# Cross-attention and a routed feed-forward layer on one core: shared expert in two portions, routing drain reordered, weight splits, warm-up matmuls and final sums moved

### What does this kernel compute?

```python
x = x + xattn(layernorm(x), ctx_1024, w_q, w_k, w_v, w_o)        # 16 heads, 77 keys per batch
xf = layernorm(x).reshape(2048, 256)
scores = sigmoid(xf @ gate_w.T)                                  # 8 experts
sel = top_k(scores + expert_bias, 2)                             # two experts per token
shared = (silu(xf @ sw1.T) * (xf @ sw3.T)) @ sw2.T               # every token
for each pair (token, expert e), s = the token's score for e:
    r = xf[token] * s
    out[token] += s * ((silu(r @ w1[e].T) * (r @ w3[e].T)) @ w2[e].T)
x = x + shared + out
```

### What does the change do?

- **Two portions.** Items 0 to 8 are shared tiles 0 to 8, items 9 to 47 the 39 list tiles, items 48 to 54 shared tiles 9 to 15. The high and low parts of a shared tile's input get buffers of their own (`HOME`; they reuse the keys' buffers once the scores are done) and are made early, in rounds 13 and 15 and beside steps 2, 3, 4, 13, 17, 21, 25, 48, 49 and 50.
- **Routing.** The groups are 4, 4, 2, 2, 2 and 2 tiles. A pair has its choice and masks in one round and its destinations in the next. POOL's scatters are issued at the end of a round: one tile in rounds 9 to 12, two tiles in rounds 13, 14 and 15, the rest behind the loop. The last two groups are written between the first steps in a new order, on all engines.
- **Second layernorm.** POOL computes only the scale and shift (`norm_scale`); ACT makes the rows with one activation, between its copy of the peaks and the exponentials. DVE finishes the statistics before it takes the maxima.
- **Weight splits.** Three parts per round in rounds 2 to 8, two in rounds 9 to 11, none later.
- **Smaller edits.** Seven matmuls on a constant tile before the first real one; gate logits one round later and ahead of `peaks`; `VALUE_SPLIT` 8 for 7; turned probabilities in banks 0, 2 and 3, so that half of the next scores can start earlier; a Silu on a dummy to load its table before it is needed.
- **Sums.** POOL adds the two routed rows of tiles 0 to 7; DVE adds them to the residual, from the last two steps on; SP, not ACT, issues the output DMAs.

```diff
-VALUE_SPLIT = 7
-SPLIT_FROM = 2
-SCATTER_LAG = 9
+VALUE_SPLIT = 8
+SPLIT_FROM, SPLIT_PARTS = 2, (3, 3, 3, 3, 3, 3, 3, 2, 2, 2)
+SCATTERS = {9: (0,), 10: (1,), 11: (2,), 12: (3,), 13: (4, 5), 14: (6, 7), 15: (8, 9)}
+SHARED_SPLIT = {13: (0, 1), 15: (2, 3)}
+SPLIT_BESIDE = {2: 6, 3: 7, 4: 8, 13: 9, 17: 10, 21: 11, 25: 12, 48: 13, 49: 14, 50: 15}
-GROUPS = ((0, 4), (4, 4), (8, 3), (11, 3), (14, 2))
-SUM_GROUPS = [(t, 2) for t in range(0, 14, 2)] + [(14, 1), (15, 1)]
+GROUPS = ((0, 4), (4, 4), (8, 2), (10, 2), (12, 2), (14, 2))
+EARLY = 9
+POOL_SUMS = 4
+SUM_GROUPS = ((0, 2), (2, 2), (4, 2), (6, 2), (8, 1), (9, 2), (11, 2), (13, 2), (15, 1))
+WARM_UP = 7
...
@@ POOL
+            def norm_scale(t):
+                pool.wait_ge(s["ln2_step"], 4 * (t + 1))
                 pool.tensor_tensor(rstd2[:, t:t + 1], ve2[:, t:t + 1], minus_half[:, :],
                                    ALU.pow).then_inc(s["rstd2_done"], 1)
-                pool.tensor_scalar(rows[:, slot * ROW:slot * ROW + DIM], resid[:, cols(t)],
-                                   mv2[:, 2 * t:2 * t + 1], rstd2[:, t:t + 1],
-                                   ALU.subtract, ALU.mult).then_inc(s["xn2_done"], 1)
+                pool.tensor_tensor(shift2[:, t:t + 1], minus_mean[:, t:t + 1], rstd2[:, t:t + 1],
+                                   ALU.mult).then_inc(s["rstd2_done"], 1)
...
             for i in range(TILES):
                 if live(i - 2):
-                    normed_rows(i - 2)
-                if i >= SCATTER_LAG:
-                    scatter(i - SCATTER_LAG)
-                low_parts(i)
+                    norm_scale(i - 2)
+                parts = parts_at(i)
+                for n in parts[:2]:
+                    low_part(n)
                 if live(i + 1):
                     query_scale(i + 1)
+                for n in parts[2:]:
+                    low_part(n)
+                for t in SCATTERS.get(i, ()):
+                    scatter(t)
+            norm_scale(TILES - 2)
+            scatter(10)
+            scatter(11)
+            norm_scale(TILES - 1)
+            scatter(12)
...
@@ ACT
+            def normed_rows(t):
+                act.wait_ge(s["rstd2_done"], 2 * t + 2)
+                need(act, scat[slot], 16 * TOPK * (t // ROW_BUFS))
+                act.activation(rows[:, slot * ROW:slot * ROW + DIM], resid[:, cols(t)], ACT.Identity,
+                               scale=rstd2[:, t:t + 1], bias=shift2[:, t:t + 1]).then_inc(s["xn2_done"], 1)
...
@@ DVE, the loop over tiles
                     residual(i - 2)
+                    residual_mean(i - 2)
+                    residual_variance(i - 2)
                 dve.wait_ge(s["s_ps"], i + 1)
                 dve.tensor_reduce(v3(row_max[:, :], 4)[:, :, 0:HEADS_PER_BANK], score_view, ...
...
                 g = group_ending(i - 3)
                 if g is not None:
                     route_choice(g)
+                    if GROUPS[g][1] == 2:
+                        route_masks(g)
+                for t in SHARED_SPLIT.get(i, ()):
+                    shared_low(t)
...
+            def summed(g):
+                if g < POOL_SUMS:
+                    dve.wait_ge(s["c_pool"], t + tiles)
+                    dve.wait_ge(s["b_added"], t + tiles)
+                    tt(acc, acc, v3(x2_t[:, :], TILES)[:, t:t + tiles, :], ALU.add).then_inc(s["c_sum"], 1)
+                    return
...
+            for n in range(5, ITEMS):
                 step_b(n)
+                if n >= ITEMS - 2:
+                    summed(n - (ITEMS - 2))
+            for g in range(2, len(SUM_GROUPS)):
+                summed(g)
...
@@ PE, before the first matmul and behind the loop over tiles
+            pe.wait_ge(s["filled"], 3)
+            for _ in range(WARM_UP):
+                mm(bank[0][:, 0:P], mean_of[:, :], mean_of[:, :])
...
-            gate_up(0, EXPERTS * EW)
             attended(TILES - 1)
-            gate_up(1, EXPERTS * EW)
+            gates(TILES - 3)
+            gate_up(0, shared)
+            attn_transposed(TILES - 1)
             normed_transposed(TILES - 2)
-            attn_transposed(TILES - 1)
-            step_b(0)
+            projected(TILES - 1)
             gates(TILES - 2)
-            projected(TILES - 1)
-            step_b(1)
-            ranks(3)
-            step_b(2)
+            gate_up(1, shared)
+            hidden_transposed(0)
+            gate_up(2, shared)
             normed_transposed(TILES - 1)
-            step_b(3)
+            ranks(len(GROUPS) - 2)
+            down(0, shared)
             gates(TILES - 1)
-            step_b(4)
-            step_b(5)
-            step_b(6)
-            ranks(4)
+            hidden_transposed(1)
+            gate_up(3, shared)
+            down(1, shared)
+            hidden_transposed(2)
+            gate_up(4, shared)
+            ranks(len(GROUPS) - 1)
             counted()
-            for n in range(7, TILES + TILES_B):
+            down(2, shared)
+            for n in range(3, ITEMS):
                 step_b(n)
```

More of the change, by code:

```diff
@@ L77, in group_ending, with placed_in, shared_tile, item_of @@
     return None
+def placed_in(i):
+    for g, (first, n) in enumerate(GROUPS):
+        if first + n - 1 + (5 if n == 4 else 4) == i:
+            return g
+    return None
 def group_of(t):
     return max(g for g, (first, _) in enumerate(GROUPS) if first <= t)
+def shared_tile(n):
+    if n < EARLY:
+        return n
+    return n - TILES_B if n > LAST_EXPERT else None
+def item_of(t):
+    return t if t < EARLY else t + TILES_B
+def split_beside(n):
+    return SPLIT_BESIDE.get(n)
 def need(eng, semaphore, value):
@@ L93, in parts_at @@
 def parts_at(i):
-    return [n for n in range(PARTS) if n // 2 + SPLIT_FROM == i]
+    if not 0 <= i - SPLIT_FROM < len(SPLIT_PARTS):
+        return []
+    done = sum(SPLIT_PARTS[:i - SPLIT_FROM])
+    return list(range(done, done + SPLIT_PARTS[i - SPLIT_FROM]))
 def cols(n, width=DIM):
@@ L186, in layer_kernel @@
     x2_hi, x2_lo = sb("x2_hi", 2 * DIM, F32R), sb("x2_lo", 2 * DIM, F32R)
+    homes = [[v[:, a:a + DIM] for v in pair] for pair, a in (
+        ((x2_hi, x2_lo), 0), ((x2_hi, x2_lo), DIM), ((k_hi, k_lo), 0), ((k_hi, k_lo), DIM),
+        ((k_hi, k_lo), 2 * BANK_COLS), ((k_hi, k_lo), 2 * BANK_COLS + DIM))]
+    shared_hi, shared_lo = ([homes[home][half] for home in HOME] for half in range(2))
     act_s, hid = sb("act_s", DIM), sb("hid", 2 * DIM)
@@ L386, in _ @@
                     y_rows[:, cols(par)], None).then_inc(b_out[par], 16)
+            for g in range(POOL_SUMS):
+                t, tiles = SUM_GROUPS[g]
+                rows_b = sum_tiles[:, t:t + tiles, :]
+                pool.wait_ge(c_in[g], 16)
+                for u in range(tiles):
+                    pool.tensor_tensor(x2_t[:, cols(t + u)], rows_b[:, u, 0:DIM], rows_b[:, u, DIM:],
+                                       ALU.add).then_inc(s["c_pool"], 1)
         @block.scalar
@@ L783, in _ @@
             residual_variance(TILES - 1)
-            step_b(1)
-            step_b(2)
-            ranks_picked(3)
-            placed(3)
-            step_b(3)
-            step_b(4)
-            route_choice(4)
-            route_masks(4)
-            step_b(5)
-            step_b(6)
+            route_masks(before_last)
+            h_low(0)
+            hidden(1)
+            ranks_picked(before_last)
+            placed(before_last)
+            hidden(2)
+            shared_added(0)
+            route_choice(last)
+            h_low(1)
+            route_masks(last)
+            shared_added(1)
+            hidden(3)
+            step_b(2)
             table = s["table_step"]
@@ L883, in scores @@
                 for half in range(2):
+                    need(pe, s["pt_out"], 3 * t + half - 1)
                     for r in range(2):
@@ L957, in ranks @@
                 first, n = GROUPS[g]
-                pe.wait_ge(s["x1_done"], min(first + n + 3, TILES))
+                pe.wait_ge(s["x1_done"], PROJECTED[g])
+                need(pe, s["peak_out"], min(first + n + (5 if n == 4 else 4), TILES))
                 w = n * EXPERTS
@@ L1006, in _ @@
                 shifted(i)
[L1007 removed]
+                g = placed_in(i)
                 if g is not None:
```

291 lines of the change are left out of this document (152 added, 139 removed).

### What did one profiled run look like?

The page is one execution under the profiler, slowest core; times in us unless marked ns, Lnnn a source line. Parts: engine busy times, 40 slices in busy tenths (PEclk is TensorE's granted clock), DMA queues, the critical chain, the costliest instruction groups (busy, mean ns, idle before and its releaser), DMA issues.

```text
span 319.1 us, 6451 instructions
## 1 busy us (share of the span) xinstructions
PE 277.7 (87%) x1961; PEld 242.6 (76%) x1961; DVE 197.5 (62%) x683; ACT 154.7 (48%) x384; POOL 150.9 (47%) x223
## 2 busy tenths in 40 slices
PE   4879999999999999989868899999999999997100
PEld 4567888888888888868657688888888888886000
DVE  1557555577756776755755877666666666664085
ACT  2145666666666666573322344556566555655000
POOL 8000666666689989986671400333333443333200
PEclk9999999999999999999995999999999999999855
DMA  7069622222213333111021432233333333321399
GB/s 220 3 97 386 217 66 68 67 67 67 66 46 112 102 94 102 67 37 67 35 102 36 152 97 73 84 102 102 118 102 103 112 104 103 101 81 54 103 378 342
DMA packets 27324, 35.37 MB, mean 111 GB/s; under 512 B 8123, under 2 KB 18619, under 8 KB 27291
## 3 DMA queue, kind: packets, MB, share of 16 engines
q1 hardware_dynamic: 18496, 22.59, 23.9%
q0 software_dynamic: 3408, 9.41, 8.4%
q10 hardware_dynamic: 5387, 2.95, 3.1%
HBM read 22.07 MB, written 12.87 MB: 110 GB/s over the span
## 4 chain that ended last, share of the span: by engine, by line
PE 62%; POOL 14%; DVE 9%; DMA 5%; issue 4%; ACT 3%; SPq 1%; POOLq 0%
PE psum L849 13%; PE psum L851 12%; PE psum L850 12%; PE psum L855 7%; PE psum L918 5%; POOL w_lo L361 5%; POOL lists L351 4%; DMA w_hi<-results 3%; POOL rows L342 3%; PE psum L873 3%; PE psum L907 2%; PE psum L934 2%; DVE row_max L681 2%; ACT probs L412 1%; POOL rstd L338 1%
## 5 line engine op out<-in xcount | busy, mean ns | idle before, releaser
L384 POOL DMA_INDIRECT results<-probs_t,place x39 | 37.4, 959 | 80.4 <-ACT probs_t L468 80.4
L849 PE MATMUL psum<-w_lo,x_hi 128*128 (+1 forms) x110 | 48.5, 441 | 0.7 <-DVE x_lo L715 0.7
L850 PE MATMUL psum<-w_hi,x_lo 128*128 (+1 forms) x110 | 44.0, 400 | 0.0
L851 PE MATMUL psum<-w_hi,x_hi 128*128 (+1 forms) x110 | 43.9, 399 | 0.0
L918 PEld LDWEIGHTS psum<-vals,probs_t 128*128 128x128 f32 x320 | 38.8, 194 | 2.9 <-issue 2.5
L918 PE MATMUL psum<-vals,probs_t 128*128 128x51 f32 x320 | 40.3, 274 | 0.0
L849 PE MATMUL psum<-w_lo,h_hi 128*128 (+1 forms) x110 | 32.4, 295 | 8.6 <-DVE h_lo L731 4.5
L351 POOL DMA_INDIRECT lists<-rows,dest x32 | 32.1, 1002 | 15.8 <-issue 8.2
L361 POOL TENSOR_TENSOR w_lo<-w_stage,w_hi 128x256 fp32r<-128x256 f32 x54 | 38.0, 735 | 0.1
L731 DVE TENSOR_TENSOR h_lo<-psum,h_hi 128x256 fp32r<-128x256 f32 x55 | 23.3, 423 | 22.5 <-ACT h_hi L398 21.8
L456 ACT ACTIVATE act_s<-psum,share 128x256 f32<-128x256 f32 x39 | 18.5, 474 | 32.2 <-issue 25.2
(11 more groups left out here) (147 smaller groups left out, 627.5 us busy)
## 6 DMA issues: line engine op xcount, KB each, us to landing
w_stage<-in_ffn SPq DMA_DIRECT2D x27, 256.0 KB, 2.7
probs<-lists SPq DMA_DIRECT2D x39, 131.0 KB
w_hi<-results SPq DMA_DIRECT2D x7, 512.0 KB, 6.4
out_x<-resid ACTq DMA_DIRECT2D x7, 256.0 KB, 6.4
lists<-pad_rows SPq DMA_DIRECT2D x9, 131.0 KB
x_t<-in_xt SPq DMA_DIRECT2D x1, 896.0 KB, 10.5
resid<-in_x SPq DMA_DIRECT2D x1, 896.0 KB, 12.3
x_t<-in_xt SPq DMA_DIRECT2D x1, 768.0 KB, 4.7
```

The lines of the kernel that those rows point to most:

```text
L384: pool.indirect_dma_start(results, bass.IndirectOffsetOnAxis(ap=place[:, j:j + 1], axis=0), y_rows[:, cols(par)], None).then_inc(b_out[par ...
L849: mm(to, ah, bl, start=start, stop=False, skip_group_check=not group)
L850: mm(to, al, bh, start=False, stop=False, skip_group_check=not group)
L851: return mm(to, ah, bh, start=False, stop=stop and group, skip_group_check=not group)
```

### How long did it take before?

| what | value |
|---|---|
| median of 3 runs | 317.82 us (317.42 to 320.69) |
| profiled execution, its own time | 320.79 us |
| span of its instructions | 319.1 us |
| mean granted clock of PE | 0.960 |
| PE, PEld, DVE, ACT, POOL busy | 277.7, 242.6, 197.5, 154.7, 150.9 us |

### What happened to the run time?

The kernel now needs 1.3% less time.

The changed kernel takes 316.88 us (median of 16 runs, 311.82 to 319.79), the kernel before 318.71 on the same chips (16 runs, 316.75 to 323.84). The ratio is 0.9871, 95% interval 0.9828 to 0.9915; it is taken over undisturbed runs alone (six of the 16 of the changed kernel, mean 314.4 us), so it is not the quotient of the two medians, and the profiled execution of the changed kernel, 317.56 us, is not among those six. The change makes the kernel faster by 0.9 to 1.7%. The prediction was 313.3 us with a range of 303.5 to 319.5.

A forecast was written before the change was run, and what follows sets the result against it. PE was taken to bound the tile loop and list items, so gains had to come from drain and end. Start and loop 0.3, drain -13.05, end +5.3 sum to -7.45: 320.79 becomes 313.3 us, range 303.5 to 319.5.

The forecast's parts named there:

- Faster, the likeliest case: Whole kernel: a measured time below 314.6 us, chance 0.61.
- the case of no difference: Whole kernel: a time between 314.6 and 321.0 us, chance 0.30.
- Start, -2.1: Before the first scores: warm-up matmuls raise the clock early, shortening four matmul groups by 0.44 us each; half of 4.2.
- Tile loop, -1.5, +1.5 and +2.4: Tile loop: new round order -1.5 us, DVE's routing in round 12 +1.5, POOL's scatters in rounds 13 to 15 +2.4.
- The two late orders: DVE's 18 routing instructions in round 12 delay round 13, +1.5 us; POOL's scatters delay ACT's rows in rounds 14, 15, +2.4.
- The 3 us that the prediction weighed: Whole sum: POOL's DMAs could each hold one DVE instruction up to 0.96 us, putting the sum some 3 us higher.
- Drain: Loop's end to first list tile: 33.7 us for 49.50, gain 15.8, less 2.75 for lost clock: -13.05 us.
- End: After the last list item: seven shared items, then DVE's adds and the last store, 27.6 us for 22.3: +5.3.
- A: Drain: PE waits for the count and loses clock; 313.3 us, chance 0.40.
- B: Rounds 13 to 15 and drain: waits are covered and the clock holds; 306.6 us, chance 0.34.
- C: Drain: routing steps lie beside POOL's DMAs and the count comes 5 us later; 318.3 us, chance 0.17.
- D: POOL waits 7.6 us for destinations ahead of tile 15's scale, delaying its count; slower, 323.7 us, chance 0.09.

The follow-up runs named there:

- gates late: The changed kernel with a round's gates behind the queries, the logits' activation and the turn of normed rows moved later: 313.97 us, ratio 0.986 to before.
- five edits: Changed kernel with gates behind queries, second-batch keys and values later, pair masks later, one tile of scatters a round, eleven shared items ahead of experts: 300.00 us.
- five without the first: The five edits with the gates ahead of the peaks again, as in the changed kernel: 305.26 us, ratio 0.953 to the kernel before.
- eleven items: The changed kernel with eleven shared items ahead of the experts instead of nine: 313.86 us, ratio 0.981 to the kernel before.

### Why was the prediction right, and where it was not?

The range held. Faster, the likeliest case, holds by the ratio; the median lies in the case of no difference, to which the prediction gave 0.30. The sum was 3.6 us too low (313.3 for 316.88). That it was no further off is partly luck: the loop came out 8.5 us above its forecast, and the four other stages, each 0.6 to 1.6 us below theirs, made half of that good. Step by step:

**Start, -2.1.** Measured -2.75, but the working was off. The timeline of the changed kernel:

```profile
1.24 3.36 PE L1084 MATMUL psum<-mean_of 128*128 128x128 f32 x14 [1.24 <-POOL val_mask L348]
4.41 2.42 PE L1089 MATMUL psum<-rows 128*128 128x154 f32 x8
...
8.52 1.16 PE L974 MATMUL psum<-x_t,wq_c 128*128 128x128 f32 x8 [0.78 <-DVE wq_c L751]
```

The seven matmuls are 14 records and last 3.36 us; the "hole of over 1 us" ahead of the first real one is not there. The clock rises at 6.81: the first group keeps its 2.42 us, the queries take 1.16 for 2.07. So three of the four groups of the upper bound became shorter, not all.

**Tile loop, -1.5, +1.5 and +2.4.** This step failed. "Bounds -1.9 and +1.1 (0.07 a round)" were drawn from waits alone; the sum has no term for a fall of the clock in the loop, whose rows before stand at 1.00. The reorder's -1.5 did not come either: rounds 6 to 11 take 7.91 each for 7.94 on average. What came are the falls in rounds 2, 3 and 5, which with round 2's idle time cost 4.9 us (10.26, 9.45 and 9.51 for 8.56, 7.91 and 7.90). Over all fourteen profiles, the clock falls once or twice within rounds 3 to 12 in each of the eight kernels with the gates ahead of the peaks, and in none of the six with the gates elsewhere. One edit made this difference twice, forward (changed kernel to gates late) and back (five edits to five without the first). So it is shown that the place of the gates decides it, together with what moves with them: ACT's tanh, and on PE the turn of the normed rows. Which of these it is, or whether only the length of the stretch counts, was not tried apart.

**The two late orders** came as argued, at the places named. PE idles 1.19 us in round 13 on DVE's maxima (+1.5 forecast) and 1.17 in round 15 behind POOL's scale (+1.2). PE's waits in rounds 13 to 15 of the changed kernel:

```profile
PE psum L995 <- DVE row_max L769: 1.2, 1, 1.2
PE psum L956 <- ACT rows L507: 1.2, 1, 1.2
```

ACT's timeline in round 14:

```profile
134.08 0.60 ACT L507 ACTIVATE rows<-resid,shift,rstd 128x256 f32<-128x256 f32 x1 [1.59 <-POOL shift L396]
134.59 1.42 ACT L478 ACTIVATE probs<-psum,rstd 128x616 f32<-128x616 f32 x2
```

In round 14 ACT waits 1.59 us for POOL, the exponentials behind it, as argued; but PE does not idle in this round, which a lower clock stretches. Rounds 12 to 15 cost 6.2 us for the 3.9 forecast; most of the rest are two falls, one in round 14, where PE is busy throughout, and one that begins in round 15's idle time.

The 3 us that the prediction weighed for DMAs of POOL that hold DVE up did not come, and the row of 0.76 us does not show such a hold. Just ahead of it, in the kernel before, an instruction of DVE with two inputs runs within such a DMA and takes 0.21:

```profile
131.32 0.96 POOL L351 DMA_INDIRECT lists<-rows,dest  x1 [0.30 <-issue]
131.46 0.21 DVE L610 TENSOR_TENSOR onehot<-iota_e,chosen 128x48 f32<-128x48 f32 x1
```

In the changed kernel eleven of DVE's instructions with two SBUF inputs lie wholly within one of POOL's indirect DMAs, and none takes over 0.03 us more than the shortest of its form. All eight slow ones in the kernel before (0.4 us or more over the shortest) overlap arithmetic of POOL with two inputs; that this is what held them is argued.

**Drain.** First list tile 32.2 us after the loop for 33.7, inside the bounds of 31 and 37 set beforehand; the count's place was right to 0.6 us, and from count to list tile the 15.87 became 14.95. PE's idle time was 7.8 us, not 10, and the fall of the clock that the idle time was to bring came. It cost 1.35 us of the list items, not 2.75: 3.9 of its 6.8 us lay ahead of the first list tile, where PE had nothing to do. The forecast counted the whole of before's 49.5 us as the price of the old drain, which took 44.6 in the kernel with the warm-up alone; that the difference of -17.3 came near the -15.8 is in part luck.

**End.** 26.84 for 27.6, and DVE's adds close it, as the runs with sums on DVE and with eleven items show. Stores did not.

**Rivals.** A was right in mechanism. B's hope that the clock holds was wrong in the drain and, more, in the loop. C and D did not occur: the count was not late, and POOL waited only 0.5 us ahead of tile 15's scale, not for the destinations. (By the prediction's own terms D decides from a wait of 5.0 us on, not 5.6: 313.3 + 5.0 + 2.75 = 321.0.) That the clock would fall where PE never idles was in none of them.

### What carries over to other kernels?

When PE is busy in every window, an edit that only reorders its work can still cost time through the clock: read the granted clock of each round, and give the matmuls that stand ahead of a fall another place. Read more than one execution before a fall is put down to an edit, and trust first the idle times and waits that repeat. Where a stage is lengthened by several causes, single edits can measure near nothing, as here; take the causes out together, then put them back one by one to see their price. Of the five edits only the gates were put back here. And fill an engine's idle time with work that is due anyway only up to its size: two items ahead of the lists fitted, a third did not.

### What did the hardware show that was not expected?

The clock falls within a stretch where the row of PE shows no idle time (9.45 busy of 9.45, clock 0.82). The Trainium skill, TensorE: Matmul & The Clock Gate, section "A second HAM failure mode: psum-queue depth-cycling", tells of a kernel in which PE idles very briefly between groups of matmuls, so often that its clock keeps falling. Here the clock falls too, once or twice in rounds 3 to 12; whether such gaps lie between the 51-column matmuls no run here shows. The same loop code has its falls in different rounds in different executions (3 and 5, 8, or 7), so one profile does not show where they lie.

At the end of the five-edit kernel one sum of DVE takes 1.20 us where three others take 2.51 together (timeline of DVE):

```profile
284.21 1.20 DVE L932 TENSOR_TENSOR resid<-resid,x_t 128x512 f32<-128x512 f32 x1 [0.62 <-POOL x_t L454]
...
287.81 2.51 DVE L932 TENSOR_TENSOR resid<-resid,x_t 128x512 f32<-128x512 f32 x3
```

The long one, and part of the three, run while POOL makes its own sums of two inputs (282.77 to 289.17); an add of this size takes 0.69 in the earlier trace rows. POOL's own adds take 0.72 there, and 1.17 when they begin during one of DVE's. This fits the turns of the two engines that the prediction weighed; it was not tried apart.
